# GpSimd makes the high parts of weight pairs 7 to 12 and the last step of the attention output, ScalarE centres the layer outputs, the table load comes first, and the steps are reordered

## The chip, the cores and the metric

The kernel runs on the eight cores of one Trainium2 chip, as one program on all of them. Each core takes one of the eight batch entries (256 rows of 512) and goes through all layers with it; the cores exchange nothing. The weights are the same for all and each core reads them for itself. The metric is the device time of the slowest core in microseconds.

## What is computed

Four layers in a row, each as x = x + LN(f(LN(x))), where LN subtracts the mean of a row and divides by its deviation (no weights). Cut to what matters:

```python
# f1: attention, 32 query heads, 8 key heads, head size 16, 256 rows, causal
qkv = x @ w_qkv.T + b_qkv;  q, k = rope(q), rope(k)
probs = softmax(mask(q @ k.T / 16));  out = (probs @ v) @ w_dense.T + b_dense
# f2: 28 experts of rank 8, the best two of each row, beside a dense layer
out = x @ base_W.T + lora(x, top2(x @ gate_W.T))
# f3: powers 1 to 6 of |gate_pre - local_point| times up, through fuse_weight, beside a gated layer of width 1248
out = up @ local.T + sum_m(d**m * up @ fuse_m.T) + (silu(x @ g.T) * (x @ u.T)) @ d.T
# f4: gated layer of width 512 with biases
out = (silu(x1) * x2) @ w3.T + b3
```

All of it is float32 in the reference, and the kernel has to come close to it.

## The kernel before, in words

**Tiles.** A core's 256 rows are two tiles (0 and 1) of 128 rows. A step of the program is written as name.index or name.index.number. For most steps the index is the tile; for the weights (`w.i.h`) it is the pair and the half, for `max`, `exp`, `probt`, `phi`, `plo`, `pv`, `ctx` and `scores` it is the attention unit, 0 to 7 for tile 0 and 8 to 23 for tile 1.

**Precision.** TensorE multiplies in a rounded float32 type. Each operand is split in a high part (rounded) and a low part (the rest), and a product is three matmuls: high x high, high x low, low x high. The weights come as 35 pairs of 128x1024 (512 KB), each in two halves of 128x512. A pair lands in one of 4 raw buffers. ScalarE writes the high part of each half into a ring of 13 pairs (`w_hi_part`, L431), GpSimd subtracts and writes the low part (`w_rest`, L384; VectorE does so for pairs 0 to 2, L570). SyncE issues the loads in one queue; load i waits until the low parts of pair i-4 are made (L337). Pairs 13 and up wait in addition for the ring place's last use. Pairs: 0 keys and values, 1 and 2 queries, 3 and 4 dense, 5 lora_a, 6 and 7 base, 8 lora_b, 9 up_gate, 10 to 13 fuse, from 14 on the gated layers.

**Attention.** For a unit, TensorE computes the scores (`scores`, L834), VectorE the negative maxima (`maxima`, L633), ScalarE the exponentials (`exps`, L477), TensorE transposes them (`probt`), ScalarE takes the high part (`phi`, L488), VectorE the low part (`plo`, L639), and TensorE multiplies with the values (`pv`, L865). Once all units of two key heads are through, `ctx_norm` (L644) on VectorE takes the reciprocals of the sums, adds three parts into `ctx_sum` and multiplies the two into the attention output; there are eight such steps (ctx.1, 3, 5, 7, 11, 15, 19, 23). The output is transposed (`ctxtr`), split (`chi` on ScalarE, `clo` on VectorE) and goes through `dense`.

**End of a layer.** `bstat` (L664) on VectorE takes mean and variance of a layer's output in PSUM and then subtracts the mean from it in place (L675); GpSimd meanwhile raises the variance to the power -1/2 (`rstd`, L380), and `back` (L677) on VectorE adds the output, scaled, to x, and takes x's own mean and variance.

**The order.** Every engine runs its steps in the order in which they stand in one hand-kept list, `ORDER` (L68), each engine picking its own; an engine that has to wait at a step lets everything behind it wait. In that list, tile 0 runs ahead: its later layers fill TensorE while tile 1 is in attention. `warm` steps are matmuls on zeros that keep TensorE's clock up.

## Time and profile before

| | |
|---|---|
| median of the timed runs | 176.65 us (176.55 to 176.67) |
| profiled execution | 178.0 us |
| its span on the slowest core (core 7) | 176.2 us |
| spans of the eight cores | 172.8 to 176.2 us |
| busy on core 7: TensorE, VectorE, ScalarE, GpSimd | 154.7, 112.8, 106.8, 99.5 us |
| granted TensorE clock, mean of a core | 0.978 (core 7) to 0.995 |
| moved by DMA | 20.14 MB a core |

The page gives each engine's busy time for the whole span; TensorE's 88% is a mean over a start in which it has little to do, an attention piece and a long piece that it fills. The list of waits is long and flat, its largest entries being those of GpSimd for ScalarE's high parts (37.0 us) and for VectorE's variances (21.8 us), and an idle engine that is not the bottleneck costs nothing. The chain that ended last is of no help here: it holds only the last addition. What tells more are the timelines of single engines, on more than one core, and the busy time by stretch.

### The profile page before, as it was taken

What the parts mean: (1) busy time and instruction counts of PE and PEld (TensorE: products, weight loads), DVE (VectorE), ACT (ScalarE), POOL (GpSimd) and SP (SyncE); (2) the same over time, 40 slices, a digit from 0 to 9 for tenths busy, and PEclk for the clock granted to TensorE, in tenths of its full rate; (3) what the DMA queues carried; (4) which work ended last, traced back from release to release, by engine and by line L of the source; (5) the groups of instructions that cost most, each with busy time, mean ns of one, the idle gap of its engine ahead of it and who ended that gap; (6) DMA issues with size and microseconds to landing.
All of it is one profiled execution on the core that took longest, in us unless ns stands there. A gap on an engine that the chain in (4) does not pass through costs nothing. (4 is left out here: it accounts for less than half of the span.)

```text
span 176.2 us, 2832 instructions; the slowest of 8 cores (172.8 to 176.2 us)
## 1 busy us (share of the span) xinstructions
PE 154.7 (88%) x972; PEld 123.6 (70%) x972; DVE 112.8 (64%) x255; ACT 106.8 (61%) x221; POOL 99.5 (56%) x99
## 2 busy tenths in 40 slices
...
GB/s 146 179 280 190 224 123 121 119 2 4 0 80 158 137 166 119 133 221 151 96 2 122 120 223 134 143 99 0 119 119 226 176 206 110 2 0 0 4 13 106
DMA packets 6354, 20.14 MB, mean 114 GB/s; under 512 B 706, under 2 KB 1090, under 8 KB 6340
## 3 DMA queue, kind: packets, MB, share of 16 engines
q1 hardware_dynamic: 6340, 19.96, 37.0%
q8 instruction: 8, 0.13, 0.3%
q14 instruction: 6, 0.05, 0.1%
...
## 5 line engine op out<-in xcount | busy, mean ns | idle before, releaser
L389 POOL TENSOR_TENSOR weights_hi_lo<-weights_raw,weights_hi_lo 128x512 fp32r<-128x512 f32 x63 | 79.6, 1288 | 37.2 <-ACT weights_hi_lo L439 37.0
L319 PE MATMUL bank<-weights_hi_lo,xT_hi_lo 128*128 128x512 f32 (+1 forms) x336 | 77.3, 369 | 5.2 <-DVE weights_hi_lo L574 1.9
L319 PEld LDWEIGHTS bank<-weights_hi_lo,xT_hi_lo 128*128 128x128 f32 x336 | 56.2, 193 | 16.9 <-POOL weights_hi_lo L389 3.0
L439 ACT ACTIVATE weights_hi_lo<-weights_raw 128x512 fp32r<-128x512 f32 x69 | 40.1, 630 | 15.9 <-PE bank L913 8.8
L484 ACT ACTIVATE probs<-bank,minus_max 128x128 f32<-128x128 f32 (+1 forms) x64 | 23.0, 460 | 0.5 <-DVE minus_max L636 0.3
L720 DVE TENSOR_TENSOR hT_hi_lo<-bank,hT_hi_lo 128x512 fp32r<-128x512 f32 (+3 forms) x14 | 8.1, 593 | 20.2 <-ACT hT_hi_lo L518 19.3
L920 PE MATMUL bank<-weights_hi_lo,hT_hi_lo 128*128 128x512 f32 x72 | 19.5, 399 | 0.0
L382 POOL TENSOR_TENSOR back_rstd<-back_mean_var,minus_half 128x1 f32<-128x1 f32 x8 | 4.4, 548 | 25.0 <-DVE back_mean_var L580 21.8
L913 PE MATMUL bank<-weights_hi_lo,hT_hi_lo 128*128 128x512 f32 (+1 forms) x66 | 17.6, 400 | 0.0
L327 PE MATMUL bank<-constants_f,probs 128*128 128x128 f32 x96 | 14.8, 277 | 3.1 <-DVE probs_lo L641 2.6
L641 DVE TENSOR_TENSOR probs_lo<-bank,probs_hi 128x512 f16<-128x512 f32 x24 | 16.3, 684 | 1.1 <-ACT probs_hi L492 0.9
L492 ACT ACTIVATE probs_hi<-bank 128x512 f16<-128x512 f32 x24 | 15.0, 630 | 2.9 <-PE bank L327 2.9
L636 DVE TENSOR_REDUCE minus_max<-bank 128x2 f32<-128x512 f32 (+1 forms) x24 | 16.2, 683 | 0.7 <-PE bank L850 0.6
L518 ACT ACTIVATE hT_hi_lo<-bank 128x512 fp32r<-128x512 f32 (+2 forms) x12 | 6.5, 542 | 14.9 <-PE bank L327 13.7
L920 PEld LDWEIGHTS bank<-weights_hi_lo,hT_hi_lo 128*128 128x128 f32 x72 | 12.9, 188 | 2.5
L327 PEld LDWEIGHTS bank<-constants_f,probs 128*128 128x128 f32 x96 | 10.8, 140 | 5.5 <-issue 2.4
L913 PEld LDWEIGHTS bank<-weights_hi_lo,hT_hi_lo 128*128 128x128 f32 (+1 forms) x66 | 12.1, 188 | 2.9 <-DVE hT_hi_lo L720 0.2
L850 PE MATMUL bank<-kT_two_heads,qT 128*128 128x256 f32 (+1 forms) x32 | 12.1, 426 | 0.0
L767 DVE SCALAR_TENSOR_TENSOR h_full<-bank,front_rstd,silu_gate 128x512 f32<-128x512 f32 (+1 forms) x6 | 4.0, 660 | 10.5 <-PE bank L319 7.8
L443 ACT ACTIVATE xT_hi_lo<-bank 128x512 fp32r<-128x512 f32 x8 | 4.8, 600 | 7.7 <-PE bank L327 7.7
L578 DVE BATCH_NORM_STATS2 bn_stats<-x 128x6 f32<-128x512 f32 x8 | 5.6, 695 | 5.5 <-DMA x<-x 5.3
L994 PE MATMUL bank<-warm_up_zeros 128*128 128x512 f32 x20 | 7.6, 526 | 1.4 <-DVE warm_up_zeros L562 1.4
...
## 6 DMA issues: line engine op xcount, KB each, us to landing
...
weights_raw<-w SPq DMA_DIRECT2D x3, 256.0 KB, 4.8
x<-x SPq DMA_DIRECT2D x2, 256.0 KB, 5.4
...
out<-x SPq DMA_DIRECT2D x2, 256.0 KB, 2.0
...
```

The lines of the kernel that those rows point to most:

```text
L319: ins = pe.matmul(bank, xT[t][:, a, k * P:(k + 1) * P], weight(name, k, b, per_pair), start=n == 0 and x == 0, stop=final and n == 3 and x ...
L327: ins = pe.transpose(bank[0:b.shape[1], n * P:(n + 1) * P], b, identf)
L389: pool.tensor_tensor(lo, full, hi.bitcast(F32), ALU.subtract).then_inc(w_lo, 1)
L439: act.activation(hi, full, ACT.Copy).then_inc(w_hi, 1)
L484: ins = act.activation(pf[:, u % 3, j * n:(j + 1) * n], Sb[u % 2][:, j * n:(j + 1) * n], ACT.Exp, scale=-1.0, bias=nb[:, u % 4, j:j + 1])
L492: act.activation(ph[:, u % 3, :], PTb[u % 2][:, :], ACT.Copy).then_inc(phi_done, 1)
L636: dve.tensor_reduce(nb[:, u % 4, 0:2 * nj], Sb[u % 2][:, :].rearrange("p (j k) -> p j k", j=2 * nj), AX_X, ALU.min).then_inc(max_done, 1)
L641: dve.tensor_tensor(pl[:, u % 3, :], PTb[u % 2][:, :], ph[:, u % 3, :], ALU.subtract).then_inc(plo_done, 1)
L720: dve.tensor_tensor(dst, src, hi.bitcast(F32), ALU.subtract).then_inc(hlo_done[t], 1)
L850: ins = pe.matmul(v[:, j, :, :], QT[t][:, p, (j0 + j) * P:(j0 + j + 1) * P], KTt[:, p, :, 0:(t + 1) * P], start=False, stop=j == nj - 1, s ...
L913: ins = pe.matmul(Ob[t][:, :], hT[t][0:rows_of, a, f * P:(f + 1) * P], weight(name, m, b)[0:rows_of], start=first and n == 0, stop=final a ...
L920: ins = pe.matmul(Ob[t][:, :], hT[t][:, a, f * P:(f + 1) * P], weight(name, f, b), start=first and x == 0, stop=final and x == 1, skip_gro ...
```

## The change

1. **GpSimd makes the high parts of pairs 7 to 12** (`HI_ON_POOL`): a `tensor_copy` of 128x512 into the rounded type, then, after a wait for it, the subtraction as before. ScalarE skips these 12 halves. The counts that others wait for are adapted (`hi_on_act`).
2. **GpSimd multiplies the attention output** (`cmul`): VectorE takes only reciprocals and sums, into two buffers each in place of one, and GpSimd multiplies them. TensorE's `pv` now waits for the sums (`ctx_summed`) and no longer for the product; VectorE's step n waits for GpSimd's product n-2.
3. **ScalarE centres the layer outputs** (`cen`): in `bstat`, VectorE writes minus the mean (128x1), and ScalarE adds it to the output in PSUM; `back` waits for that.
4. **A first activation of ScalarE on a few zeros** (`probe`), so that the function table is loaded before anything else waits.
5. **A new order** of all steps, with 24 warm-up matmuls for 20. In the start, VectorE now has w.0, w.0.1 ahead of stats.1, ScalarE has norm.0, w.0, xhi.0, w.0.1, bias.0 and w.1 to w.3.1 ahead of norm.1, and w.5, w.5.1 ahead of qhi.0. GpSimd's queue begins stats.0, bias.0, stats.1, bias.0.1, evac.0, then pairs 3 to 5, evac.1, w.6, w.6.1, w.7, w.7.1, w.8, cmul.1, w.8.1, cmul.3, w.9, cmul.5, cmul.7, w.9.1, w.10, w.10.1, bstat.0, w.11, back.0, w.11.1 and w.12. On ScalarE route.1 stands ahead of silu.0 and w.16.1; on VectorE bstat.1.3 stands ahead of back.0.3. SyncE's code is unchanged.

```diff
--- before.py
+++ after.py
@@ -46,6 +46,7 @@
 
 RAW, RING = 4, 13
 FIRST_LO = 3
+HI_ON_POOL = range(7, 13)
 
 
 
@@ -66,43 +67,45 @@
 
 
 ORDER = """
-stats.0 warm.0 warm.1 bias.0 warm.2 norm.0 warm.3 stats.1 warm.4 w.0 warm.5 warm.6 warm.7 w.0.1 xhi.0 norm.1
-xlo.0 w.1 w.1.1 warm.8 warm.9 w.2 w.2.1 warm.10 ropek.0 warm.11 evac.0 warm.12 warm.13 move.0 w.3 xhi.1 w.3.1
-w.4 warm.14 bias.0.1 w.4.1 lntr.0 warm.15 rope.0 w.5 qhi.0 warm.16 kv.0 kv.0.1 kkeep.0 evac.1 warm.17 xlo.1
-qkeep.0 qlo.0 qkeep.0.1 kv.0.2 lntr.1 kv.0.3 w.5.1 ropek.1 warm.18 warm.19 q.0 qkeep.0.2 q.0.1 max.0 qkeep.0.3
...
-bstat.0.3 back.0.3 d.0.13 htr.1.3 d.0.14 d.0.15 d.1.12 d.1.13 bstat.1.3 d.1.14 move.1.1 d.1.15 back.1.3
+warm.0 stats.0 norm.0 xlo.0 w.0 xhi.0 warm.1 warm.2 warm.3 warm.4 w.0.1 bias.0 stats.1 move.0 bias.0.1 w.1 w.1.1
+warm.5 warm.6 warm.7 w.2 warm.8 w.2.1 evac.0 w.3 w.3.1 norm.1 warm.9 w.4 ropek.0 rope.0 w.4.1 lntr.0 warm.10
+warm.11 xhi.1 w.5 w.5.1 warm.12 xlo.1 warm.13 qlo.0 qhi.0 kkeep.0 kv.0 ropek.1 warm.20 warm.21 max.0 evac.1
+max.1 qkeep.0 qkeep.0.1 w.6 w.6.1 max.2 w.7 plo.0 qkeep.0.2 w.7.1 warm.22 w.8 max.3 cmul.1 w.8.1 rope.1 exp.0
...
+ctxtr.0 scores.11 scores.12 exp.16 probt.10 max.17 plo.14 dense.0 scores.13 dense.0.1 w.12 max.18 orders.0
+probt.11 xhi.0.1 phi.14 phi.15 exp.17 plo.15 phi.16 scores.14 pv.8 route.0 scores.15 exp.18 dense.0.2 max.19
...
+probt.20 lntr.0.2 plo.21 scores.23 powers.0 cmul.19 move.1 plo.22 plo.23 probt.21 pv.18 tayin.0 phi.23 ctx.19
+chi.1 cmul.23 tayin.0.1 ctx.23 hhi.0.1 tayin.0.2 clo.1 tayin.0.3 hlo.0.1 probt.22 pv.19 g.0 cen.1 probt.23 pv.20
+xhi.1.1 hhi.0.2 pv.21 bstat.1 back.1 g.0.1 tayt.0 pv.22 pv.23 g.0.2 g.0.3 ctxtr.1 dense.1 xlo.1.1 dense.1.1 w.16
+route.1 w.16.1 w.17 dense.1.2 hlo.0.2 dense.1.3 tayd.0 tayd.0.1 tayd.0.2 w.17.1 tayt.0.1 lntr.1.1 tayd.0.3
...
+g.1.15 u.1.14 hhi.1.6 u.1.15 d.0.12 d.0.13 hlo.1.6 bstat.0.3 bstat.1.3 back.0.3 cen.0.3 htr.1.3 d.0.14 d.0.15
+d.1.12 d.1.13 d.1.14 back.1.3 d.1.15 cen.1.3
 """
 
 
@@ -151,6 +154,7 @@
         bias_raw = sb(top, "bias_raw", [BROWS, NBIAS], F32)
         lp = sb(top, "local_point", [P, P], F32)
         idle = sb(top, "warm_up_zeros", [P, H], F32R)
+        probe = sb(top, "table_probe", [1, 8], F32)
         cf = sb(top, "constants_f32", list(cons_f.shape), F32)
         cb = sb(top, "constants_bf16", list(cons_b.shape), BF16)
         X = tiles(top, "x", [P, H], F32)
@@ -162,13 +166,15 @@
         rsf = tiles(top, "front_rstd", [P, 1], F32)
         mvb = tiles(top, "back_mean_var", [P, 3], F32)
         rsb = tiles(top, "back_rstd", [P, 1], F32)
+        minus = tiles(top, "output_minus_mean", [P, 1], F32)
         xmean = tiles(top, "x_mean_minus_plus", [P, 2], F32)
         offs = tiles(top, "front_minus_mean_rstd", [P, 1], F32)
         mhalf = sb(top, "minus_half", [P, 1], F32)
         cfac = sb(top, "order_factor", [P, 8], F32)
         vp = tiles(top, "v_parts_and_one", [P, NKV, VC], BF16)
         nb = sb(top, "minus_max", [P, 4, QPK], F32)
-        csum = sb(top, "ctx_sum", [P, P], F32)
+        csum = sb(top, "ctx_sum", [P, 2, P], F32)
+        rden = sb(top, "ctx_reciprocal", [P, 2, 8], F32)
 
         pf = sb(top, "probs", [P, 3, H], F32)
         ph = sb(top, "probs_hi", [P, 3, H], FP16)
@@ -250,7 +256,8 @@
                               "qkept", "vp_ready", "chi", "clo", "route_diff", "route_exp", "hs", "hhi", "hlo",
                               "powers", "silu", "g_biased", "hmul", "x_final"))
         fvar_done, frstd_done, bvar_done, brstd_done = (sems(n) for n in ("fvar", "frstd", "bvar", "brstd"))
-        x_new = sems("x_new")
+        ctx_summed = sem("ctx_summed")
+        x_new, minus_ready = sems("x_new"), sems("output_minus_mean")
         offs_ready, x_moved, centred = sems("front_offset"), sems("x_mean_moved"), sems("output_centred")
         max_done, exp_done, phi_done, plo_done, ctx_done = (sem(n) for n in ("max", "exp", "phi", "plo", "ctx_normed"))
 
@@ -264,6 +271,10 @@
         def halves(i, h):
 
             return 2 * i + h + 1 - (i > HALF_PAIR)
+
+        def hi_on_act(i, h):
+
+            return halves(i, h) - sum(1 + last_half(x) for x in HI_ON_POOL if x < i)
 
         def split_wait(eng, i, h):
 
@@ -311,7 +322,7 @@
                 if n < 2 and k % (per_pair // 2) == 0:
                     pair, half = PAIR[name] + k // per_pair, k % per_pair // (per_pair // 2)
                     if order is HIGH_FIRST and b == 0:
-                        pe.wait_ge(w_hi, halves(pair, half))
+                        pe.wait_ge(w_hi, hi_on_act(pair, half))
                     elif order is HIGH_FIRST or b == 0:
                         split_wait(pe, pair, half)
                 if n == 2 and x == 0 and lo_done is not None:
@@ -377,6 +388,15 @@
                 pool.memset(KTt[64 - 64 * h:128 - 64 * h, :, h, :].bitcast(F32), 0.0).then_inc(s_init, 1)
                 pool.wait_ge(s_init, h + 2)
 
+            def ctx_norm(u):
+                t, p, _, _ = unit(u)
+                n = NPAIR * t + p
+                pool.wait_ge(ctx_summed, n + 1)
+                pool.tensor_tensor(ctx[t][:, p * P:(p + 1) * P].rearrange("p (h d) -> p h d", d=HD),
+                                   csum[:, n % 2, :].rearrange("p (h d) -> p h d", d=HD),
+                                   rden[:, n % 2, :].unsqueeze(2).broadcast_to([P, 8, HD]),
+                                   ALU.mult).then_inc(ctx_done, 1)
+
             def rstd(t, n, var_done, mv, rs, done):
                 pool.wait_ge(var_done[t], n + 1)
                 pool.tensor_tensor(rs[t][:, :], mv[t][:, 2:3], mhalf[:, :], ALU.pow).then_inc(done[t], 1)
@@ -385,7 +405,13 @@
                 if i < FIRST_LO:
                     return
                 full, hi, lo = half_of(i, h)
-                pool.wait_ge(w_hi, halves(i, h))
+                if i in HI_ON_POOL:
+                    pool.wait_ge(s_raw[i % RAW], 16 * (i // RAW + 1))
+                    if i >= RING:
+                        pool.wait_ge(*last_use(i - RING))
+                    ch.link(pool.tensor_copy(hi, full))
+                else:
+                    pool.wait_ge(w_hi, hi_on_act(i, h))
                 pool.tensor_tensor(lo, full, hi.bitcast(F32), ALU.subtract).then_inc(w_lo, 1)
 
             def bias_rest(n):
@@ -419,6 +445,8 @@
                     w_rest(i, n)
                 elif step == "bias":
                     bias_rest(n)
+                elif step == "cmul":
+                    ctx_norm(i)
                 elif step == "evac":
                     v_parts(i)
                 elif step == "stats" or step == "back" and n < 3:
@@ -429,6 +457,8 @@
         @block.scalar
         def _(act):
             def w_hi_part(i, h):
+                if i in HI_ON_POOL:
+                    return
                 full, hi, _ = half_of(i, h)
                 if i == 0 and h:
                     act.wait_ge(s_first_half, 16)
@@ -540,6 +570,10 @@
                 act.activation(xn[t][:, :], X[t][:, :], ACT.Identity, bias=offs[t][:, :],
                                scale=rsf[t][:, :]).then_inc(xn_ready[t], 1)
 
+            def centre(t, n):
+                act.wait_ge(minus_ready[t], n + 1)
+                act.activation(Ob[t][:, :], Ob[t][:, :], ACT.Identity, bias=minus[t][:, :]).then_inc(centred[t], 1)
+
             def move(t, n):
 
                 if n:
@@ -547,7 +581,9 @@
                     act.wait_ge(fvar_done[t], 4)
                 act.activation(X[t][:, :], X[t][:, :], ACT.Identity, bias=xmean[t][:, n:n + 1]).then_inc(x_moved[t], 1)
 
-            mine = {"norm": norm, "move": move, "w": w_hi_part, "orders": lambda t, n: orders(), "bias": lambda t, n: bias(n),
+            act.wait_ge(warm_ready, 1)
+            act.activation(probe[0:1, :], idle[0:1, 0:8].bitcast(F32), ACT.Copy)
+            mine = {"norm": norm, "cen": centre, "move": move, "w": w_hi_part, "orders": lambda t, n: orders(), "bias": lambda t, n: bias(n),
                     "xhi": xhi, "evac": lambda t, n: evac(t), "qhi": lambda t, n: qhi(t),
                     "kkeep": lambda t, n: kkeep(t), "qkeep": qkeep, "exp": lambda u, n: exps(u),
                     "phi": lambda u, n: phi(u), "chi": lambda t, n: chi(t), "route": lambda t, n: route(t),
@@ -570,7 +606,7 @@
             def w_rest(i, h):
                 if i < FIRST_LO:
                     full, hi, lo = half_of(i, h)
-                    dve.wait_ge(w_hi, halves(i, h))
+                    dve.wait_ge(w_hi, hi_on_act(i, h))
                     dve.tensor_tensor(lo, full, hi.bitcast(F32), ALU.subtract).then_inc(w_lo_first, 1)
 
             def mean_var(src, t, mv, done):
@@ -645,16 +681,14 @@
                 t, p, _, _ = unit(u)
                 v = PVb[t][p % 2][:, 0:8 * VC].rearrange("p (h d) -> p h d", d=VC)
                 dve.wait_ge(pv_done, u + 1)
-                if NPAIR * t + p:
-
-                    dve.wait_ge(ctx_done, NPAIR * t + p)
-                rden = PVb[t][p % 2][:, 8 * VC:8 * VC + 8]
-                dve.reciprocal(rden, v[:, :, 3 * HD])
-                ch.link(dve.tensor_reduce(csum[:, :].rearrange("p (h d) -> p h d", d=HD),
-                                          v[:, :, 0:3 * HD].rearrange("p h (x d) -> p h d x", d=HD), AX_X, ALU.add))
-                dve.tensor_tensor(ctx[t][:, p * P:(p + 1) * P].rearrange("p (h d) -> p h d", d=HD),
-                                  csum[:, :].rearrange("p (h d) -> p h d", d=HD),
-                                  rden.unsqueeze(2).broadcast_to([P, 8, HD]), ALU.mult).then_inc(ctx_done, 1)
+                n = NPAIR * t + p
+                if n >= 2:
+
+                    dve.wait_ge(ctx_done, n - 1)
+                dve.reciprocal(rden[:, n % 2, :], v[:, :, 3 * HD])
+                dve.tensor_reduce(csum[:, n % 2, :].rearrange("p (h d) -> p h d", d=HD),
+                                  v[:, :, 0:3 * HD].rearrange("p h (x d) -> p h d x", d=HD), AX_X,
+                                  ALU.add).then_inc(ctx_summed, 1)
 
             def clo(t):
                 dve.wait_ge(chi_done[t], 1)
@@ -672,7 +706,7 @@
                                       ALU.add).then_inc(bvar_done[t], 1)
                 else:
                     mean_var(Ob[t][:, :], t, mvb, bvar_done)
-                dve.tensor_scalar(Ob[t][:, :], Ob[t][:, :], mvb[t][:, 0:1], None, ALU.subtract).then_inc(centred[t], 1)
+                dve.tensor_scalar(minus[t][:, :], mvb[t][:, 0:1], -1.0, None, ALU.mult).then_inc(minus_ready[t], 1)
 
             def back(t, n):
 
@@ -871,7 +905,7 @@
                     pe.wait_ge(qkept[t], NPAIR)
                 n = NPAIR * t + p
                 if first and p >= 2:
-                    pe.wait_ge(ctx_done, n - 1)
+                    pe.wait_ge(ctx_summed, n - 1)
                 pe.wait_ge(plo_done, u + 1)
                 v = PVb[t][p % 2][:, 0:8 * VC].rearrange("p (g j d) -> p g j d", g=2, j=QPK)
                 for b in range(2 * nj * (t + 1)):
```

## Rows read from the trace of the kernel before

**Rows 1.** stretches of core 7: length, busy us and count by engine, clock, DMA share, GB/s
```profile
34.00:82.00 48.00, 41.15 (x392) 32.28 (x390) 46.00 (x103) 43.60 (x104) 25.96 (x23) 1.00 0.35 105
...
90.00:171.00 81.00, 79.79 (x402) 64.38 (x400) 38.59 (x84) 37.93 (x67) 52.65 (x47) 1.00 0.30 98
```

**Rows 2.** timeline of ScalarE on core 7: start, us, instructions, idle time before
```profile
4.29 1.28 ACT L451 ACT_TABLE_LOAD   x1 [4.29 <-DMA constants_f<-cf]
...
13.91 2.18 ACT L439 ACTIVATE weights_hi_lo<-weights_raw 128x512 fp32r<-128x512 f32 x4
...
23.01 1.03 ACT L462 ACTIVATE q_parts<-bank 128x1024 fp32r<-128x1024 f32 x1 [1.84 <-DVE bank L608]
...
28.08 2.18 ACT L484 ACTIVATE probs<-bank,minus_max 128x128 f32<-128x128 f32 x8
...
85.05 0.60 ACT L496 ACTIVATE xT_hi_lo<-bank 128x512 fp32r<-128x512 f32 x1 [3.89 <-PE bank L327]
```

**Rows 3.** the same timeline on core 0
```profile
24.62 2.18 ACT L484 ACTIVATE probs<-bank,minus_max 128x128 f32<-128x128 f32 x8
...
81.61 0.60 ACT L496 ACTIVATE xT_hi_lo<-bank 128x512 fp32r<-128x512 f32 x1 [3.88 <-PE bank L327]
```

**Rows 4.** timeline of VectorE on core 7 in the start
```profile
10.61 0.69 DVE L578 BATCH_NORM_STATS2 bn_stats<-x 128x6 f32<-128x512 f32 x1 [4.61 <-DMA x<-x]
...
14.55 2.50 DVE L574 TENSOR_TENSOR weights_hi_lo<-weights_raw,weights_hi_lo 128x512 fp32r<-128x512 f32 x4 [0.80 <-ACT weights_hi_lo L439]
16.97 0.22 DVE L605 TENSOR_TENSOR rope_tmp<-bank,constants_f 128x64 f32<-128x64 f32 x1
...
20.75 0.42 DVE L605 TENSOR_TENSOR rope_tmp<-bank,constants_f 128x256 f32<-128x256 f32 x1 [1.98 <-PE bank L799]
```

**Rows 5.** timeline of TensorE on core 7, the query product
```profile
16.76 3.72 PE L319 MATMUL bank<-weights_hi_lo,xT_hi_lo 128*128 128x512 f32 x12
```

**Rows 6.** SyncE's timeline; issue to landing of pairs 1 and 2
```profile
3.42 0.90 SPq L345 DMA_DIRECT2D weights_raw<-w  x2
...
DMA to landing us min/median/max: 8.2/9.0/9.7
```

**Rows 7.** groups by form: count, busy us, mean ns, idle before
```profile
L548 ACT ACTIVATE x<-x,x_mean_minus_plus 128x512 f32<-128x512 f32 x4 | 2.9, 726 | 0.0
...
L405 POOL CAST v_parts_and_one<-v_full 128x128 bf16<-128x128 f32 x2 | 1.0, 507 | 3.8 <-ACT v_full L455 3.8
...
L406 POOL TENSOR_TENSOR v_rest<-v_full,v_parts_and_one 128x128 f32<-128x128 f32 x2 | 0.9, 430 | 0.2
...
L407 POOL CAST v_parts_and_one<-v_rest 128x128 bf16<-128x128 f32 x2 | 0.6, 298 | 0.1
...
L590 DVE TENSOR_SCALAR x_mean_minus_plus<-front_mean_var 128x1 f32<-128x1 f32 x2 | 0.3, 151 | 0.7 <-POOL front_rstd L382 0.7
```

**Rows 8.** timeline of VectorE on core 7 in attention
```profile
34.79 0.51 DVE L653 TENSOR_REDUCE ctx_sum<-bank 128x128 f32<-128x384 f32 x1
35.33 0.29 DVE L655 TENSOR_TENSOR x_normed<-ctx_sum,bank 128x128 f32<-128x128 f32 x1
35.54 0.69 DVE L641 TENSOR_TENSOR probs_lo<-bank,probs_hi 128x512 f16<-128x512 f32 x1
...
52.48 0.75 DVE L675 TENSOR_SCALAR bank<-bank,back_mean_var 128x512 f32<-128x512 f32 x1
...
57.32 0.68 DVE L641 TENSOR_TENSOR probs_lo<-bank,probs_hi 128x512 f16<-128x512 f32 x1
```

**Rows 9.** timeline of GpSimd on core 7
```profile
43.05 1.28 POOL L389 TENSOR_TENSOR weights_hi_lo<-weights_raw,weights_hi_lo 128x512 fp32r<-128x512 f32 x1 [13.04 <-ACT weights_hi_lo L439]
...
52.77 0.54 POOL L382 TENSOR_TENSOR back_rstd<-back_mean_var,minus_half 128x1 f32<-128x1 f32 x1
```

**Rows 10.** last addition in VectorE's timeline; the output's DMA group
```profile
173.00 0.75 DVE L682 SCALAR_TENSOR_TENSOR x<-bank,back_rstd,x 128x512 f32<-128x512 f32 x1
...
out<-x SPq DMA_DIRECT2D x2, 256.0 KB, 2.0
```

More of the change, by code:

```diff
@@ L79 @@
-plo.9 pv.6 qtr.1.2 scores.10 probt.8 pv.7 scores.11 clo.0 plo.10 w.7.1 probt.9 qkeep.1.2 max.13 exp.13 ctxtr.0
-scores.12 bstat.0 qkeep.1.3 w.8 max.14 back.0 w.8.1 exp.14 probt.10 plo.11 phi.11 dense.0 xhi.0.1 w.9 dense.0.1
-xlo.0.1 max.15 dense.0.2 scores.13 dense.0.3 phi.12 scores.14 plo.12 qtr.1.3 w.9.1 probt.11 pv.8 exp.15 phi.13
-max.16 pv.9 pv.10 ctx.11 lntr.0.1 exp.16 scores.15 scores.16 probt.12 probt.13 pv.11 w.10 moeh.0 moeh.0.1 plo.13
-max.17 w.10.1 probt.14 scores.17 w.11 moeh.0.2 exp.17 max.18 route.0 phi.14 plo.14 exp.18 base.0 phi.15
```

54 lines of the change are left out of this document (27 added, 27 removed).

## The prediction

> **What bounds the kernel now.** First I compared the cores' spans (172.8 to 176.2 us; profiled execution 178.0, so 1.8 us lies around the span of the slowest core, core 7), and then looked for the point at which the cores part. In ScalarE's timeline core 7 has its first exp at 28.08 us and the rounding of the transposed context of tile 1 (step chi.1) at 85.05; core 0 has the same two at 24.62 and 81.61 [rows 2, 3]. Both are 56.97 to 56.99 us apart. So everything that separates the cores happens before the first exp, and the kernel falls into three pieces: a start (28.08 us on core 7), attention (57.0 us) and a rest of some 88 us.
>
> The stretch view says who limits each piece [rows 1]. In 34 to 82 us VectorE is busy 46.0 of 48 us, ScalarE 43.6, TensorE 41.2, GpSimd only 26.0. VectorE is the bound, ScalarE is close behind, TensorE has 6.8 us idle. In 90 to 171 us TensorE is busy 79.8 of 81: there only a changed amount of TensorE work, or a starved TensorE, moves the time. GpSimd's spare time sits in one place: it idles 13.04 us up to 43.05 because ScalarE, which makes the high parts in its own queue, comes to pair 6 only then [rows 9].
>
> In the start, DMA decides. VectorE waits 4.61 us for the second half of x, which lands at 10.6 [rows 4]. Behind that wait stand, in its queue, the low parts of pair 0; behind the norm.1 that follows from it on ScalarE stand the high parts of pairs 1 and 2, which start at 13.91 [rows 2], though pair 1, issued at 3.4, landed 8.2 us later, and pair 2, issued at 3.9, 9.7 us later [rows 6]: at 11.6 and 13.6.
>
> **The start.** The new order puts w.0 before stats.1 on VectorE, and w.1 to w.3 before norm.1 on ScalarE, so that x's late half blocks nothing. High parts of pair 2: landing at 13.6 plus two halves of 0.55 (four took 2.18) give 14.7, against 16.1. Low parts, 0.63 each (four took 2.50 [rows 4]), end at 15.5, against 17.05. The query product waits for little else: 12 matmuls took 3.72 us, 0.31 each at the low clock [rows 5], and six of them and the bias are left at 15.5, so it ends at about 17.2 instead of 20.7. But VectorE first has the keys' rotation, from 16.97 to 18.77 before, now from 15.7 to 17.5; then the queries' rotation, which took 20.75 to 23.0 [rows 4], now ends at 19.8. ScalarE's qhi.0, 23.01 before [rows 2], has moved behind w.5.1, whose DMA is issued once pair 1's low parts are done (some 2.5 us earlier) into a queue that is still full; I take 20.2 for it. From there to the first exp I leave the 5.07 us as they are (the work in between is of equal count). **Start: -2.8 us on core 7**, bounds -1.4 (only the high parts come earlier) and -3.4 (the query product's full shift). Core 0 already had its first exp 3.46 us earlier; its pair 5 becomes the limit and I give it about -1. The cores come closer together.
>
> The table load pulled up: 1.28 us stood at 4.29, after the wait for the constants [rows 2]; now it runs during the wait. norm.0 can start some 0.4 us earlier, and xhi.0 is no longer behind w.0.1. Both feed the key product, which the landing of pair 2 hides: 0, with that cover gone -0.4. If the loader picked a set without exp for the probe, one more load of 1.28 us would stand ahead of the first exp: +1.3 as upper bound, unlikely, since before one load served both. Four more warm-up matmuls (24 for 20) lie in the start, where TensorE waits: 0, at most +1.
>
> **Attention, VectorE.** In a ctx step the reduction starts at 34.79, the multiplication at 35.33 and the next operation at 35.54 [rows 8]. Without multiplication and chain wait the next one could start about 0.43 after the reduction (0.51 less the 0.08 by which neighbours overlap): 0.32 saved. Six of the eight steps lie ahead of the last pair: 1.9. Centring occupied 0.75 (52.48 [rows 8]) and is replaced by a 128x1 operation of 0.15 [rows 7], each 0.08 less by overlap: about 0.6 each, two in attention: 1.2. Sum -3.1. ScalarE loses 12 roundings of 0.55 (6.6 us) and gains two centrings of 0.73 [rows 7]; this brings it from 43.6 to some 38.5 and takes it out of VectorE's way, which may bring back part of VectorE's 2 us idle. **Attention: -3.2 us**, bounds -1 (the loops exp, transpose, high, low part hold it anyway) and -5 (VectorE's idle goes too). TensorE's busy time then is about 49 of 54 us: not yet the bound.
>
> **Attention, GpSimd.** A copy of 128x512 to the rounded type does not occur in the trace. Near rows [rows 7, 9]: a 128x128 cast took 298 ns, a 128x128 subtraction 430, a 128x512 subtraction 1.28 us. The two subtractions give 2.2 ns an element; the cast is 132 ns cheaper over 128 elements, 1.03 an element, hence 1.2 ns an element and 298 + 384 x 1.2 = 0.76 us, with the chain's wait 0.82. Bounds: 0.59 with the wait (half that slope) and 1.35 (as the subtraction); the farthest row, the other cast at 507 ns for 128, scales to 2.0. I take 0.82, nearest to the contiguous cast. That is 12 x 0.82 + 8 x 0.43 = 13.3 us more on GpSimd, beside 26 of 48: it fits in sum. The queue must fit too. From w.3 (about 17.3) to the reciprocal root of bstat.0 it holds 6 + 2 subtractions (10.0), evac.1 (1.6), pairs 7 to 10 (8 x (1.25 + c)) and four ctx multiplications (1.8): it arrives at 40.7 + 8c = 47.3 for c = 0.82. That root came at 52.77 before [rows 9]; in the new order it is due at about 52.6 + 1.8 (three VectorE steps moved ahead of bstat.0) - 2.8 - 1.4 = 50.2. Likewise cmul.7 arrives at 36.9 + 5c = 41.0 and ctxtr.0 wants it at about 42. No stall below c = 1.2. SP issues nothing new and waits on the low parts as before; they come earlier up to pair 12, so no load is later.
>
> A rule of the Trainium skill speaks against the move: GPSIMD Engine Reference, Specifications, says that GpSimd's SBUF interfaces are shared with VectorE and that VectorE instructions with two SBUF inputs or in a two-port mode contend. In this trace plo took 0.69 at 35.54 with GpSimd idle and 0.68 at 57.32 with GpSimd subtracting [rows 8], so for VectorE's attention work (one input in PSUM) it shows no price; its rival stands below.
>
> **The rest and the tail.** ctx.23 now ends on GpSimd: 0.43 and a hop for 0.29, while ScalarE waits for it (3.89 idle before 85.05 [rows 2]): +0.25, but g.0.2 and g.0.3 now stand ahead of ctxtr.1 and fill it. Centring on ScalarE costs each layer end about 0.1 (0.15 for the small operation, a hop, 0.73 for 0.75), hidden by the other tile except in the last. Two table loads fewer on ScalarE (route.1 before silu.0) lie beside a full TensorE: 0; if ScalarE's high parts of pairs 16 and 17, now behind xhi.1.1 and route.1, come too late, TensorE waits: up to +2. At the very end back.0.3 moves behind bstat.1.3, so both results leave within a microsecond of each other, where one landed in 2.0 us [rows 10] with the queue to itself: +0.4, bounds 0 and +1.2, besides the last addition at 173.00 moving by 0.1. **Rest: +0.4.**
>
> **Sum.** -2.8 - 3.2 + 0.4 = -5.6 against the profiled 178.0: 172.4. The median of the timed runs is 176.65, 1.35 lower, and as the rest is rigid that must be an earlier start. Interpolated between core 7 (-2.8) and core 0 (-1, 3.46 earlier) the start then gives -2.1, and 176.65 - 2.1 - 3.2 + 0.4 = 171.75, say 171.7.
>
> **Rivals.** (a) Only one of the two gains arrives: DMA arrival rules the start again (w.5 ahead of qhi.0), or attention is held by its latency loops. Then -1 to -2.9: 173.7 to 175.6. For it: queues fuller at the start; against: VectorE 96% busy. (b) The gain is eaten up in the rest, where the whole order of TensorE's steps differs: 176.65. For it: TensorE is at 98.5% there and can only lose; it needs 5 us of new idle, and the trace had 1.2. (c) Slower: the rounding on GpSimd is dear. Place: back.0 on VectorE waits for the root behind w.10.1. The stall is 40.7 + 8c - 51.4 (1.2 us of cover from max.16 and plo.12): nothing at c = 1.34, 4.9 at 1.95, from where the kernel is slower; at the farthest row's 2.0 it is about 177.1, and with pairs 11 and 12 behind it up to 180. (d) Sharing between GpSimd and VectorE: if VectorE stood still for the 13.3 us of new GpSimd time, attention would lose 13.3 - 3.2: 187. The rule above would give this; the equal 0.69 and 0.68 leave it little.
>
> **Chances.** Forecast (168.8 to 173.6) 0.70; (a) 0.16; (b) 0.05, of which 0.03 within 0.2%; (c) 0.07; (d) 0.02. About 0.2% is what a measurement of this kernel can tell from no change. Range: the forecast's bounds (-1.4 - 1 + 1.2 at the weak end, -3.4 - 5 at the strong one) with most of (a): 169.3 to 175.0. Faster 0.87 (forecast, (a) and 0.01 of (b)), same 0.03, slower 0.10.
>
> **What would show it.** First exp of the slowest core near 25.3 and the cores' first exps within 2 us; chi.1 some 54 us after it; TensorE in the last 85 us as full as before; the GpSimd copy near 0.8 us; back.0 not waiting for the root. Wrong it would be if VectorE shows waits on GpSimd's products in attention, if plo grows above 0.7 us, or if TensorE waits for weights after chi.1.

## The result and the profile after

The changed kernel takes 175.95 us (174.9 to 176.54, 15 runs), the kernel before 176.55 (15 runs); the ratio is 0.9955 [0.9936, 0.9973]. Faster, but by 0.6 us where 4.9 were forecast, and outside the range. A few executions, of either kernel, had one half of the chip at a lower clock; they are left out of the medians and ratios here and below. The profiled execution took 176.15 us, with spans of 172.2 to 174.4 us; core 1 is the slowest. Its ScalarE timeline, as in [rows 2]:

```profile
0.73 1.28 ACT L585 ACT_TABLE_LOAD   x1 [0.73 <-PEq L1109]
...
12.41 1.14 ACT L469 ACTIVATE weights_hi_lo<-weights_raw 128x512 fp32r<-128x512 f32 x2
13.82 1.15 ACT L469 ACTIVATE weights_hi_lo<-weights_raw 128x512 fp32r<-128x512 f32 x2 [0.28 <-DMA weights_raw<-w]
...
23.25 1.03 ACT L492 ACTIVATE q_parts<-bank 128x1024 fp32r<-128x1024 f32 x1 [0.18 <-DVE bank L644]
...
28.31 1.92 ACT L514 ACTIVATE probs<-bank,minus_max 128x128 f32<-128x128 f32 x7
...
83.22 0.60 ACT L526 ACTIVATE xT_hi_lo<-bank 128x512 fp32r<-128x512 f32 x1 [4.65 <-PE bank L338]
```

By piece: the first exp of the slowest core is at 28.31 us (28.08 before), of all cores 26.22 to 28.31 (24.62 to 28.08 before). From there to chi.1 it is 54.9 us on every core, 2.1 less than before. From chi.1 to the end of the last addition it is 88.66 (88.70). So attention gave 2.1 us and the rest nothing. The start was to give 2.1 and took back 1.5 instead; these 1.5 are what is left of the timed medians (0.6 - 2.1), since a profile shows one execution only. The reason stands in two timelines of core 1, VectorE's (compare [rows 4]):

```profile
13.06 4.99 DVE L610 TENSOR_TENSOR weights_hi_lo<-weights_raw,weights_hi_lo 128x512 fp32r<-128x512 f32 x4 [1.30 <-ACT weights_hi_lo L469]
...
20.99 0.42 DVE L641 TENSOR_TENSOR rope_tmp<-bank,constants_f 128x256 f32<-128x256 f32 x1 [0.98 <-PE bank L833]
```

and GpSimd's at the same time:

```profile
13.24 2.72 POOL L421 TENSOR_TENSOR bias_dense_out<-bias_raw,bias_dense_out 2x1024 fp32r<-2x1024 f32 x1
15.92 0.75 POOL L431 CAST v_parts_and_one<-v_full 128x128 bf16<-128x128 f32 x1
16.75 0.75 POOL L432 TENSOR_TENSOR v_rest<-v_full,v_parts_and_one 128x128 f32<-128x128 f32 x1
17.57 0.64 POOL L433 CAST v_parts_and_one<-v_rest 128x128 bf16<-128x128 f32 x1
18.29 0.43 POOL L434 TENSOR_TENSOR v_parts_and_one<-v_rest,v_parts_and_one 128x128 bf16<-128x128 f32 x1
```

VectorE's four low parts of pairs 1 and 2 took 4.99 us where they took 2.50, on all cores (4.76 to 5.00). GpSimd's three operations beside them took 0.75, 0.75 and 0.64; the fourth, behind the end of the subtractions at 18.05, 0.43. The new order put bias.0.1 and evac.0 of GpSimd there.

The slowest core lost more than the 2.5 us of the subtractions. TensorE waited for them (1.36 and 1.22 us busy of 2), and then its granted clock fell to the lower of its two levels, 0.50 of full speed (1.2 in place of 2.4 GHz), in the middle of the query product. The first four rows below are core 1 of the changed kernel, the others core 5 of the run with GpSimd's two steps later, which follows in the experiments (columns as in [rows 1]):

```profile
14.00:16.00 2.00, 1.36 (x4) 0.48 (x3) 2.00 (x1) 1.85 (x5) 2.00 (x2) 1.00 0.32 119
16.00:18.00 2.00, 1.22 (x2) 0.46 (x2) 2.00 (x4) 0.43 (x1) 1.85 (x3) 0.83 0.25 49
18.00:20.00 2.00, 1.94 (x6) 1.51 (x6) 1.86 (x10) 1.67 (x3) 1.92 (x4) 0.50 0.94 246
20.00:22.00 2.00, 2.00 (x13) 1.65 (x11) 0.98 (x4) 0.76 (x3) 2.00 (x2) 0.82 0.60 229
...
14.00:16.00 2.00, 1.92 (x7) 1.39 (x8) 1.92 (x8) 1.85 (x6) 0.45 (x1) 1.00 1.12 286
16.00:18.00 2.00, 2.00 (x15) 1.68 (x14) 1.86 (x7) 2.00 (x4) 2.00 (x2) 1.00 0.76 156
18.00:20.00 2.00, 2.00 (x14) 1.72 (x13) 1.97 (x3) 0.87 (x3) 1.77 (x6) 1.00 0.97 268
20.00:22.00 2.00, 1.01 (x9) 0.80 (x7) 0.55 (x2) 1.99 (x4) 2.00 (x2) 1.00 0.70 233
```

The clock fell on cores 1, 2, 6 and 7. There 5.1 to 5.2 us lie between the last subtraction and the end of rope.0, and the first exp comes at 26.84 to 28.31; on the other four it is 4.1 us, and 26.22 to 26.58. So about 1.1 us of the slowest core's start went through the clock. The wait alone did not decide it: core 0, busy 0.83 and 1.41 of 2 us in the same stretches, kept 1.00. In the kernel before, too, the three cores whose clock stayed at 1.00 (0, 2 and 4) had the earliest first exps, 24.62 to 25.26 for 26.16 to 28.08 on the others; the landings of the loads may not be all that parted the cores.

The stretches of core 1 (columns as in [rows 1]) and three groups (columns as in [rows 7]):

```profile
34.00:82.00 48.00, 42.01 (x425) 33.96 (x423) 45.44 (x102) 38.80 (x94) 29.65 (x37) 1.00 0.31 105
90.00:171.00 81.00, 77.82 (x394) 63.08 (x394) 35.73 (x85) 39.33 (x71) 52.78 (x47) 1.00 0.30 98
...
28.31:83.22 54.91, 47.52 (x455) 37.86 (x453) 49.29 (x109) 44.46 (x113) 35.58 (x43) 1.00 0.32 110
```

```profile
L412 POOL CAST weights_hi_lo<-weights_raw 128x512 fp32r<-128x512 f32 x12 | 7.3, 611 | 0.0
...
L575 ACT ACTIVATE bank<-bank,output_minus_mean 128x512 f32<-128x512 f32 x8 | 5.3, 662 | 13.5 <-DVE output_minus_mean L709 13.5
...
L395 POOL TENSOR_TENSOR x_normed<-ctx_sum,ctx_reciprocal 128x128 f32<-128x128 f32 x8 | 3.2, 404 | 10.6 <-DVE ctx_sum L689 10.6
```

### The profile page after: what moved, and what is told of

Same layout as the page of the kernel before. It is cut to its first block, busy times and chain, and to the rows that moved or that the text cites. A ratio compares the mean times of both kernels' runs of the same rounds, so it can differ in the third digit from the quotient of the medians.

```text
span 174.4 us, 2846 instructions; the slowest of 8 cores (172.2 to 174.4 us)
## 1 busy us (share of the span) xinstructions
PE 155.3 (89%) x976; PEld 124.0 (71%) x976; DVE 108.1 (62%) x247; ACT 104.0 (60%) x216; POOL 110.4 (63%) x119
## 4 chain that ended last, share of the span: by engine, by line
PE 51%; DVE 19%; ACT 17%; issue 5%; DMA 4%; POOL 1%; SPq 1%; DVEq 0%; ACTq 0%
PE bank L330 27%; PE bank L954 10%; PE bank L338 7%; ACT probs L514 7%; PE bank L947 6%; DMA weights_raw<-w 4%; DVE weights_hi_lo L610 3%; ACT probs_hi L522 3%; DVE probs_lo L677 2%; DVE x L716 2%; DVE bn_stats L614 2%; ACT qT L505 2%; DVE minus_max L672 1%; ACT weights_hi_lo L469 1%; DVE powers L774 1%
## 5 line engine op out<-in xcount | busy, mean ns | idle before, releaser
L330 PE MATMUL bank<-weights_hi_lo,xT_hi_lo 128*128 128x512 f32 (+1 forms) x336 | 75.7, 365 | 2.9 <-DVE weights_hi_lo L610 1.0
L330 PEld LDWEIGHTS bank<-weights_hi_lo,xT_hi_lo 128*128 128x128 f32 x336 | 55.6, 192 | 14.7 <-DVE weights_hi_lo L610 2.3
L469 ACT ACTIVATE weights_hi_lo<-weights_raw 128x512 fp32r<-128x512 f32 x57 | 33.3, 622 | 3.9 <-PE bank L947 2.6
L514 ACT ACTIVATE probs<-bank,minus_max 128x128 f32<-128x128 f32 (+1 forms) x64 | 22.4, 448 | 0.2
L402 POOL TENSOR_TENSOR back_rstd<-back_mean_var,minus_half 128x1 f32<-128x1 f32 x8 | 4.4, 548 | 24.5 <-DVE back_mean_var L616 20.2
L522 ACT ACTIVATE probs_hi<-bank 128x512 f16<-128x512 f32 x24 | 14.4, 621 | 4.9 <-PE bank L338 2.7
L575 ACT ACTIVATE bank<-bank,output_minus_mean 128x512 f32<-128x512 f32 x8 | 5.3, 662 | 13.5 <-DVE output_minus_mean L709 13.5
L1028 PE MATMUL bank<-warm_up_zeros 128*128 128x512 f32 x24 | 9.8, 552 | 1.4 <-DVE warm_up_zeros L598 1.4
L395 POOL TENSOR_TENSOR x_normed<-ctx_sum,ctx_reciprocal 128x128 f32<-128x128 f32 x8 | 3.2, 404 | 10.6 <-DVE ctx_sum L689 10.6
```

What stands on the lines that cost most here:

```text
L330: ins = pe.matmul(bank, xT[t][:, a, k * P:(k + 1) * P], weight(name, k, b, per_pair), start=n == 0 and x == 0, stop=final and n == 3 and x ...
L469: act.activation(hi, full, ACT.Copy).then_inc(w_hi, 1)
L514: ins = act.activation(pf[:, u % 3, j * n:(j + 1) * n], Sb[u % 2][:, j * n:(j + 1) * n], ACT.Exp, scale=-1.0, bias=nb[:, u % 4, j:j + 1])
L522: act.activation(ph[:, u % 3, :], PTb[u % 2][:, :], ACT.Copy).then_inc(phi_done, 1)
L1028: pe.matmul(Sb[0][:, :], idle[:, 0:P], idle[:, :], start=True, stop=True, skip_group_check=True)
```

## The experiments

The experiments came in four groups. The kernel before took 176.5, 177.0, 176.8 and 177.6 us beside them, so what is compared is each run's ratio to it.

**GpSimd's two steps later.** In GpSimd's queue alone, bias.0.1 goes behind w.5.1 and evac.0 behind w.3.1:

```diff
-            for step, i, n in STEPS:
+            for step, i, n in moved(STEPS, (("bias", 0, 1), ("w", 5, 1)), (("evac", 0, 0), ("w", 3, 1))):
```

> The kernel after the change, with two steps moved in GpSimd's queue alone: the low parts of the dense bias (bias.0.1) behind w.5.1, the value parts of tile 0 (evac.0) behind w.3.1. Nothing is left out. Theory (the two engines disturb each other: VectorE's four subtractions of pairs 1 and 2, which read two SBUF operands, took 4.76 to 5.00 us beside GpSimd's work instead of 2.5): they take about 2.5 us again, the first exp comes some 2 us earlier on every core, chi.1 follows it 54.9 us later as now, and the time is about 174. Rival (the start is held by DMA and by TensorE at its low clock): the subtractions get shorter but the first exp moves by less than 0.5 us, and the time stays within 0.5 us of 175.95.

Measured: 173.58 us, 0.9814 [0.9785, 0.9843]. The subtractions take 2.50 to 2.73 us again, the first exps come at 24.48 to 25.46, the other two pieces are unchanged (54.9, 88.6). The place of these two steps is the cause of 2.5 us (0.9955 less 0.9814). No core's clock falls between 16 and 28 us here, so part of the 2.5 can be the clock behind the wait and not the wait itself; no run parts the two. On core 5, ScalarE's view shows what is now last ahead of the first exp:

```profile
19.36 1.15 ACT L478 ACTIVATE weights_hi_lo<-weights_raw 128x512 fp32r<-128x512 f32 x2 [1.13 <-DMA weights_raw<-w]
20.42 1.01 ACT L501 ACTIVATE q_parts<-bank 128x1024 fp32r<-128x1024 f32 x1
```

It is the landing of pair 5, ahead of qhi.0 in the new order; rope.0 ended at 19.42.

**The engine moves undone, one by one**, on the changed kernel: first `HI_ON_POOL = ()`, then the multiplication back in VectorE's ctx step (reading `csum` and `rden` from SBUF), then the centring on VectorE.

> The kernel after the change without its first part: ScalarE makes the high parts of pairs 7 to 12 again, at the places where they stand in the new order. Nothing is left out. If VectorE alone binds attention, 6.6 us more on ScalarE cost little: first exp to chi.1 at most 0.7 us over 54.9. If ScalarE's queue held attention together with VectorE, it grows by 1.5 to 3 us. The start is unchanged in both.

> The kernel after the change without its second part: VectorE multiplies the attention output again, after its wait for the sum. Nothing is left out. By the price of a step (0.32 us, six to eight of them) first exp to chi.1 grows from 54.9 by 1.9 to 2.4 us. If TensorE and latency bind attention, it grows by less than 1.

> The kernel after the change without its third part: VectorE subtracts the mean again. Nothing is left out. By its price (0.6 us, twice) first exp to chi.1 grows from 54.9 by 1.2 us, and from chi.1 to the last addition nothing changes but the tail (under 0.7 us, as the second tile's centring now stands in VectorE's queue ahead of back.0.3).

Measured: 1.0348 [1.0308, 1.0387], 1.0215 [1.0172, 1.0258] and 1.006 [1.0028, 1.0093]; first exp to chi.1 is 58.2 to 60.5, 56.9 to 59.6 and 55.7 to 55.8 us. Each move is worth keeping in this order of steps. The first two cost more than was expected. Without the first, attention grew by 3.3 to 5.6 us for at most 3, and the start was not unchanged: the first exp came at 28.4 to 29.9 us, as four halves (w.7 to w.8.1) now stood ahead of exp.0 on ScalarE. The multiplication's price is not its 0.29 us: with both inputs in SBUF it took 1.29 us once on core 0. That explains a part. Attention grew by 3.6 to 4.7 us for 1.9 to 2.4 on seven cores (2.0 on the eighth), and where the rest comes from isn't shown. First VectorE's row, then GpSimd's:

```profile
44.03 1.29 DVE L688 TENSOR_TENSOR x_normed<-ctx_sum,ctx_reciprocal 128x128 f32<-128x128 f32 x1
...
43.91 1.27 POOL L415 TENSOR_TENSOR weights_hi_lo<-weights_raw,weights_hi_lo 128x512 fp32r<-128x512 f32 x1
```

It ended (45.32) when GpSimd's subtraction, begun before it, had ended (45.18).

**The start's order alone, in the kernel before**, GpSimd's queue kept:

> The kernel before with only the start's order of the change on VectorE, ScalarE and TensorE (first weight subtractions ahead of the second tile's statistics, high parts of pairs 1 to 3 ahead of norm.1, lntr.1 behind the query product); GpSimd keeps its old queue, and no work moves between engines. Theory (the order is good, what spoils it is GpSimd working beside VectorE's subtractions): the four subtractions stay near 2.5 us together, the first exp comes at about 25.5 on the slowest core as in the run with the late GpSimd steps, the rest of the kernel stays at 56.95 and 88.7 us, so the time falls by 0.8 to 1.2 us, to 175.3 to 175.7. Rival (the new start order is worth nothing by itself): 176.5. Second rival (the order itself is bad): above 177.

Measured: 0.9986 [0.9962, 1.001]. The subtractions take 2.50 to 2.60, but the order by itself brings nothing that can be measured; here too qhi.0 stood behind pair 5, whose rounding on core 5 began as it landed, at 20.27, and the first exp of that core came at 26.36 in place of the 25.5 expected.

**What disturbs.** Four spare memsets, or four copies, in GpSimd's queue behind the root of stats.1, on top of the later steps:

```diff
+                if (step, i) == ("stats", 1):
+                    for _ in range(4):
+                        ch.link(pool.memset(spare[:, :].bitcast(F32), 0.0))
```

> As the run with the late GpSimd steps (173.6 us), with four memsets of 128x512 on GpSimd behind the root of stats.1, which only write. Theory A (the two engines disturb each other when both read SBUF): VectorE's subtractions of pair 2 keep 1.29 us for two, time 173.6. Theory B (any GpSimd access to SBUF disturbs): they stretch to 2 us or more and the first exp moves by as much, time 174.3 or more.

> The same with four copies of 128x512 with rounding in place of the memsets (one input each). Theory (one input on GpSimd is enough where VectorE has two SBUF inputs): VectorE's subtractions of pair 2 take up to 2.5 us for two in place of 1.29, the copies themselves more than 0.61 each, the first exp comes up to 1.2 us later, time 174.0 to 174.8. Rival (only operations of two inputs on GpSimd disturb): unchanged, 173.6.

Measured: beside memsets VectorE's four subtractions kept 2.50 to 2.63 us (on core 3 the memsets had ended before the subtractions began); beside copies they took 3.7 to 4.2, and the copies 967 ns each on core 5 (611 in the groups above). One GpSimd input is enough, and a write alone does nothing to the subtractions. The times, 0.993 [0.9886, 0.9974] and 0.9885 [0.986, 0.991], can't tell the two apart, and the first was not expected: the theory wanted 0.981. In the profile the end of rope.0 does tell them apart, 19.2 to 19.8 us beside memsets (core 3 aside) and 20.3 to 21.4 beside copies. The first exp beside memsets hung on something else. Pair 5 was rounded from 18.9 to 20.4 us, where it was 18.0 to 19.4 in the run with the later steps, and two cores came to 28 us: core 3, as pair 1 landed only at 14.5, and core 7, where TensorE was busy 1.04 and 0.96 of 2 us and then had a granted clock of 0.50 from 24 to 26 us. Why the loads landed later is open.

**What bounds attention.** First, on top of the later GpSimd steps, rope.1 ahead of max.2 on VectorE with q.1.1 and q.1.3 earlier on TensorE, against 1.78 us of idle time of VectorE. Then spare operations that nothing waits for, in the changed kernel: two on ScalarE ahead of exp.4 and two ahead of phi.19, and in the next run two on VectorE ahead of plo.5 and two ahead of plo.16.

> As the run with the late GpSimd steps (173.6 us), and in attention the query product's second half of tile 1 earlier (q.1.1 behind kv.1.3, q.1.3 behind q.1.2) and rope.1 ahead of max.2 on VectorE, as in the kernel before. Theory (VectorE's 1.78 us of idle time ahead of max.2 is what the attention piece lacks against the forecast): the idle shrinks to about 0.6, first exp to chi.1 falls from 54.9 to about 53.7, time 172.4. Rival (that idle is cover for another engine and comes back behind the next step): 173.6. A worse one: exp.2 now waits for max.2, up to +1.

> The changed kernel with four spare copies of 128x512 on ScalarE that nothing waits for: two ahead of exp.4 (some 9 us behind the first exp) and two ahead of phi.19 (some 42 us behind it); about 1.1 us each pair. Theory (from the idle times of the trace: ScalarE bounds the first 24 us of attention, VectorE the rest): the first dose arrives in full at the point where ScalarE first idles and in the whole piece, the second nearly not, since ScalarE has 1.9 us of idle time behind it; first exp to chi.1 54.9 + 1.1 to 1.4. Rival, the prediction's view (VectorE bounds all of attention): first exp to chi.1 stays within 0.3 us of 54.9.

> The changed kernel with four spare memsets of 128x512 on VectorE that nothing waits for: two ahead of plo.5 and two ahead of plo.16; about 0.9 us each pair. Theory (ScalarE bounds the first 24 us, VectorE the rest): the first dose is swallowed by VectorE's 0.87 us of idle time behind it, the second arrives in full; first exp to chi.1 54.9 + 0.9 to 1.1. Rival, the prediction's view (VectorE bounds all of attention): + 1.8.

Measured: 0.9853 [0.9833, 0.9873] with 54.9 us from first exp to chi.1, so the idle time came back one step later (1.64 us ahead of another maximum). The spare operations gave 1.0144 [1.011, 1.0178] on ScalarE and 1.0097 [1.007, 1.0125] on VectorE, of two and four executions. ScalarE's first pair (1.04 us) shifted chi.0 by 1.03 us, and chi.1 came 1.8 later in all; VectorE's first pair (0.95 us) shifted chi.0 by 0.70, and chi.1 came 1.5 later. Both pairs of both engines arrive, at 70% or more, which neither theory had for both. An explanation that fits is that exp, transposition, high and low part follow each other in a chain that both engines lengthen. On three cores of ScalarE's run chi.1 was another 1.45 us late. Core 1 by stretch:

```profile
34.00:36.00 2.00, 0.85 (x12) 0.62 (x12) 2.00 (x5) 2.00 (x5) 1.92 (x3) 1.00 0.41 123
36.00:38.00 2.00, 0.92 (x5) 0.77 (x6) 0.76 (x2) 2.00 (x9) 1.92 (x3) 0.70 0.36 143
38.00:40.00 2.00, 2.00 (x17) 1.96 (x17) 1.29 (x2) 1.05 (x2) 0.10 (x1) 0.50 0.34 55
40.00:42.00 2.00, 1.89 (x22) 1.60 (x19) 1.92 (x4) 1.74 (x7) 0.00 (x0) 0.95 0.51 207
```

TensorE, busy 0.85 and 0.92 of 2 us, then has half its clock (0.50, the lower of 1.2 and 2.4 GHz). On core 0, busy 0.85 and 1.36 in the same stretches, the clock stayed at 1.00.

**Work off ScalarE, and qhi.0 ahead of pair 5**, on top of the later GpSimd steps: first `HI_ON_POOL = range(6, 13)` with qkeep.0.3 behind qkeep.0.2; then also w.5, w.5.1 behind qkeep.0.1 on ScalarE.

> As the run with the late GpSimd steps (173.6 us there, 174.6 where the kernel before took 177.0), and GpSimd makes the high part of pair 6 too, with qkeep.0.3 behind qkeep.0.2 on ScalarE: ScalarE loses 1.1 us right ahead of the stretch that it bounds. Theory (ScalarE bounds the first 24 us of attention): first exp to chi.1 falls from 54.9 to 53.8 to 54.3, the first exp itself may come up to 0.4 earlier; time lower by 0.6 to 1.2. Rival (VectorE bounds): 54.9 and an unchanged time. Worse: GpSimd is 1.4 us later at cmul.5 and cmul.7, where it had 1.6 us to spare.

> The same, and w.5, w.5.1 behind qkeep.0.1 on ScalarE, so that qhi.0 doesn't stand behind the landing of pair 5. Theory (on cores where pair 5 lands later than rope.0 ends, that landing sets the first exp): the latest cores gain up to 1 us over the kernel with pair 6 on GpSimd, the others nothing, since ScalarE's work up to the first exp is the same; time lower by 0.2 to 0.8. Rival (the landing of pair 2 rules): the same time.

Measured: 0.9843 [0.9818, 0.9868] and 0.9972 [0.9946, 0.9998]. The first brought nothing (54.7 to 55.3). Pair 6 stood ahead of the first exp on ScalarE but not in the chain to it: on the slowest core 5.04 us lie between qhi.0 and the first exp with it and without it. The second has all first exps at 24.2 to 24.9 us, as expected, and loses it in attention (56.3 on three cores, 57.8 on the five others; core 1 of these has a clock of 0.51 from 46 to 48 us, core 0 of the three keeps 1.00). GpSimd now reaches its product of ctx.7 too late; TensorE on core 0:

```profile
44.27 0.66 PE L347 MATMUL bank<-constants_f,x_normed 128*128 128x128 f32 x4 [1.91 <-POOL x_normed L404]
```

**The end of attention, and the repair of the last run.** In the kernel before, VectorE had finished tile 0's powers and was at its last two low parts (from 81.07) when the last high part, phi.23, was ready at 81.16. ScalarE's and VectorE's rows on core 7:

```profile
80.56 0.60 ACT L492 ACTIVATE probs_hi<-bank 128x512 f16<-128x512 f32 x1 [1.82 <-PE bank L327]
...
81.07 1.29 DVE L641 TENSOR_TENSOR probs_lo<-bank,probs_hi 128x512 f16<-128x512 f32 x2
```

In the changed kernel, core 1, the views of VectorE, ScalarE and TensorE show:

```profile
77.69 1.88 DVE L774 SCALAR_TENSOR_TENSOR powers<-powers,order_factor,bank 128x128 f32<-128x128 f32 x5
79.60 1.29 DVE L677 TENSOR_TENSOR probs_lo<-bank,probs_hi 128x512 f16<-128x512 f32 x2
...
77.96 0.60 ACT L522 ACTIVATE probs_hi<-bank 128x512 f16<-128x512 f32 x1 [0.45 <-PE bank L914]
...
83.86 0.72 PE L330 MATMUL bank<-weights_hi_lo,xT_hi_lo 128*128 128x512 f32 x2 [0.69 <-ACT xT_hi_lo L526]
```

The last high part is there at 78.56, but VectorE finishes tile 0's powers first. From the first exp to the last high part it is 50.25 us, 2.8 less than before (53.1). From there to chi.1 it is 4.66, 0.8 more than before (3.89): a part of what VectorE had won was lost in its own queue at the end. The edit makes only two of the six powers ahead of plo.22:

```diff
+                if (step, i) == ("ctx", 23):
+                    powers(0, rest=True)
...
-            for step, i, n in STEPS:
+            for step, i, n in moved(STEPS, (("tayt", 0, 0), ("ctxtr", 1, 0))):
```

The second kernel is the one with pair 6 on GpSimd and qhi.0 ahead of pair 5, with bias.0.1 behind cmul.7 on GpSimd; the third has both edits.

> As the run with the late GpSimd steps (173.6 us; 0.981 of the kernel before), and on VectorE the last four of the six powers are made behind ctx.23 in place of ahead of plo.22, with tayt.0 behind ctxtr.1 on TensorE. In the trace of the changed kernel phi.23 is ready at 78.56 us, but VectorE is in powers.0 until 79.57, and TensorE then idles 0.82, 0.22, 0.18 and 0.69 us up to the first product behind chi.1. Theory (what attention lacks against the forecast lies behind phi.22, in VectorE's queue): first exp to chi.1 falls from 54.9 to 53.7 to 54.0; if TensorE's idle time goes with it, the time falls by 0.8 to 1.2, to a ratio of 0.975. Rival (the rest is TensorE's work and only its idle time of 1.9 us counts, which comes back behind tayt.0): chi.1 comes earlier and the last addition does not; ratio 0.981.

> As the run with pair 6 on GpSimd and qhi.0 ahead of pair 5 (175.85 us, ratio 0.997), with GpSimd's bias.0.1 (2.4 us) behind cmul.7 in place of behind w.5.1. There cmul.7 came 1.4 us late, the fourth reciprocal to chi.0 took 3.26 us for 2.0, and some cores lost another 1.45 us at half the TensorE clock. Theory (GpSimd's queue sets chi.0 there): first exp to chi.1 is back at 54.7, without the dips, and with the first exp of all cores at 24.2 to 24.9 the time is some 172.6 (ratio 0.976). Rival (qhi.0 ahead of pair 5 harms by itself): above 174.

> Both of the last two changes together. If both hold and lie one behind the other: ratio 0.970, some 171.5 us. If the rest of the kernel swallows the earlier chi.1: as the run with the late bias, 0.976.

Measured: 0.9737 [0.97, 0.9773], 0.9746 [0.9719, 0.9774] and 0.9648 [0.9617, 0.9679]; the last is 171.6 us and beats both kernels. Core 4 of the first, in the same three views:

```profile
76.66 0.35 DVE L784 SCALAR_TENSOR_TENSOR powers<-powers,order_factor,bank 128x128 f32<-128x128 f32 x1
77.04 1.29 DVE L686 TENSOR_TENSOR probs_lo<-bank,probs_hi 128x512 f16<-128x512 f32 x2
...
80.66 0.60 ACT L535 ACTIVATE xT_hi_lo<-bank 128x512 fp32r<-128x512 f32 x1 [3.13 <-PE bank L347]
...
81.31 1.89 PE L339 MATMUL bank<-weights_hi_lo,xT_hi_lo 128*128 128x512 f32 x7 [0.25 <-ACT xT_hi_lo L535]
```

First exp to chi.1 is 53.4 there, with the last high part where it was (50.26) and 3.13 from it to chi.1; it is 54.7 in the second (first exps 24.2 to 24.8 on seven cores, 25.99 on one) and 53.2 in the third. The last addition ends 88.3 us behind chi.1 in the first and the third, 88.6 in the second: nothing of it came back. The causes add up.

## Why the prediction was wrong, by its own steps

- **Start, -2.1 us: failed.** It rose by 1.5. The step that failed is "low parts, 0.63 each (four took 2.50)": the price came from a row with GpSimd nearly silent, and the new GpSimd order, though listed, was not laid beside VectorE's. That is 2.5 us, on some cores with TensorE's clock behind it. The warning was in the trace of the kernel before. In GpSimd's timeline on core 7 the first copy of evac.0, beside VectorE's last subtraction, took 0.73 us, and that of evac.1 0.29:

```profile
16.48 0.73 POOL L405 CAST v_parts_and_one<-v_full 128x128 bf16<-128x128 f32 x1 [3.77 <-ACT v_full L455]
...
27.11 0.29 POOL L405 CAST v_parts_and_one<-v_full 128x128 bf16<-128x128 f32 x1
```

  The 507 ns mean of [rows 7] hides it; I read it as spread of the copy's price.
- **Start, the second miss, about 1.** With the disturbance gone, "20.2 for qhi.0" holds (20.42 on the slowest core). But the timed base lay 1.35 us below the profile's, and I interpolated the gain there (-2.1), as if the start could reach 24.6; pair 5 ahead of qhi.0 holds it near 25.5 on the slowest core. With qhi.0 ahead of pair 5 all cores come to 24.2 to 24.9; in the time it showed only together with the late bias. That is rival (a)'s "DMA arrival rules the start again". The 1 us itself is what is left of the start's miss, not measured alone.
- **Table load, four more warm-ups: right,** the load runs at 0.73 and costs nothing that shows.
- **Attention, -3.2: -2.1.** The single prices held: the next step starts 0.43 us behind the reduction, VectorE's busy time from first exp to chi.1 fell by 3.7 us (53.0 to 49.3), and undoing the centring alone costs 0.9 for the 1.2. The step that failed is that VectorE's time passes into the end one to one: its idle time rose by 1.7 (54.9 less 49.3 = 5.6; 57.0 less 53.0 = 3.9). At the last high part 2.8 of the 3.2 had arrived; 0.8 of them went again between it and chi.1, where VectorE makes powers.0 first. Splitting that gave 1.5.
- **GpSimd in attention: right.** The copy takes 0.61 us with 0.70 to the start of its subtraction (0.82 taken, bounds 0.59 to 1.35); the queue waits for VectorE and not the reverse. Its margin is small: with pair 6 added and an earlier first exp, attention took 1.4 us more (2.9 on five cores), until bias.0.1 moved behind cmul.7.
- **Rest, +0.4: 0.** The piece kept its 88.7 us. TensorE was busy 77.8 us in 90 to 171 for 79.8 before, in a stretch that now reaches 1.9 us nearer to the end; and the two results leave with 2.1 us to landing.
- **Rival (d), given 0.02,** is the mechanism that decided, at another place and price than I gave it: not through the work that moved to GpSimd, but through GpSimd's old work in a new place. The 0.69 and 0.68 of [rows 8] compare subtractions with one input in PSUM, where no price shows; the start's have two in SBUF. The Trainium skill, SBUF — State Buffer, section SBUF: two separate sides, says that a VectorE operation with two SBUF inputs and a GpSimd operation that reads SBUF exclude each other for a whole instruction; the runs agree (0.29 to 1.29 us, copies disturb, memsets don't). I had weighed the rule over a whole stretch and not by operation.

Together: 2.5 + 1.0 + 1.1 - 0.4 = 4.2 of the 4.25 us missed. As the 1.0 is a remainder, that the sum closes proves nothing; the 2.5 and the 1.1 stand on runs and rows of their own. The bounds named for the range give 168.3 to 175.5, a little wider than the 169.3 to 175.0 stated; 175.95 lies outside both.
